# Reordering the first turns of a software-pipelined attention and expert layer: gates, key searches, a tanh, and the start of a GpSimd subtraction

**Profiler page.** The page is one execution under the profiler, slowest core; times in us unless marked ns, Lnnn a source line. Parts: engine busy times, 40 slices in busy tenths (PEclk is TensorE's granted clock), DMA queues, the critical chain, the costliest instruction groups (busy, mean ns, idle before and its releaser), DMA issues.

```text
span 1153.1 us, 48007 instructions
## 1 busy us (share of the span) xinstructions
PE 1105.1 (96%) x19164; PEld 1006.3 (87%) x19164; DVE 983.3 (85%) x4212; ACT 765.1 (66%) x2582; POOL 330.8 (29%) x151
## 2 busy tenths in 40 slices
PE   6988999999999999999999999999999999999868
PEld 4777999899999989999998989988999999999857
DVE  3589988898888889888888988888988888898882
ACT  4774777666777766677766667766668776666411
POOL 4131233323223332322333222333232233322210
PEclk9997999999999999999999999999999999999988
DMA  8053665564556566545656644646644665654590
GB/s 220 25 128 102 160 160 117 131 160 126 120 151 159 111 138 153 124 131 148 159 100 148 147 118 131 160 94 154 153 121 129 153 137 111 160 141 125 129 212 11
DMA packets 304949, 154.53 MB, mean 134 GB/s; under 512 B 282736, under 2 KB 295896, under 8 KB 296536
## 3 DMA queue, kind: packets, MB, share of 16 engines
q1 hardware_dynamic: 304727, 151.47, 54.4%
HBM read 79.62 MB, written 4.72 MB: 73 GB/s over the span
## 4 chain that ended last, share of the span: by engine, by line
PE 90%; DVE 4%; issue 2%; DMA 2%; SPq 1%; ACT 1%; DVEq 0%
PE bank L1387 19%; PE bank L1111 13%; PE bank L1090 12%; PE bank L1124 10%; PE bank L1157 9%; PE bank L1244 5%; PE bank L1165 3%; PE bank L1207 3%; PE bank L1219 3%; PE bank L1145 2%; PE bank L1181 2%; PE bank L1258 2%; PE bank L1234 1%; PE bank L1140 1%; PE bank L1223 1%
## 5 line engine op out<-in xcount | busy, mean ns | idle before, releaser
L1387 PE MATMUL bank<-ue,coef 128*128 128x256 f32 x1024 | 234.9, 384 | 1.4 <-ACT coef L449 1.4
L1387 PEld LDWEIGHTS bank<-ue,coef 128*128 128x128 f32 x1024 | 192.5, 193 | 28.3 <-ACT coef L449 1.6
L386 POOL TENSOR_TENSOR rstd<-veps,minus_half 128x1 f32<-128x1 f32 x32 | 66.1, 2067 | 445.1 <-DVE veps L865 445.1
L376 POOL TENSOR_TENSOR zll<-zl 128x2048 bf16<-128x2048 f32 x32 | 115.2, 3600 | 201.4 <-DVE r_h L843 201.3
L1111 PE MATMUL bank<-uc,hot_r 128*128 128x32 bf16 x5952 | 156.7, 177 | 13.1 <-issue 12.4
L1111 PEld LDWEIGHTS bank<-uc,hot_r 128*128 128x128 bf16 x5952 | 153.1, 96 | 18.0 <-issue 14.7
L1090 PEld LDWEIGHTS bank<-z,hot_rT 128*128 128x128 bf16 x1984 | 151.2, 96 | 14.9 <-issue 14.2
L1090 PE MATMUL bank<-z,hot_rT 128*128 128x32 bf16 x1984 | 156.4, 177 | 4.0 <-DVE picked L708 2.4
L708 DVE TENSOR_TENSOR picked<-bank,hot_c 64x256 f32<-64x256 f32 x256 | 108.1, 422 | 57.9 <-PE bank L1090 46.8
L487 ACT ACTIVATE P<-bank,smax 128x64 f32<-128x64 f32 x512 | 151.8, 350 | 6.7 <-DVE smax L736 5.7
L1090 PE MATMUL bank<-zl,hot_rT 128*128 128x32 bf16 x1984 | 155.9, 176 | 0.0
(11 more groups left out here) (162 smaller groups left out, 2161.7 us busy)
## 6 DMA issues: line engine op xcount, KB each, us to landing
hot_rT<-expert_rows SPq DMA_DIRECT2D x62, 1024.0 KB, 6.4
xt<-in_x SPq DMA_DIRECT2D x32, 128.0 KB, 2.5
out<-x1k SPq DMA_DIRECT2D x32, 128.0 KB, 2.2
ct<-in_ctx SPq DMA_DIRECT2D x32, 64.0 KB, 2.5
ue<-in_L_ffn_up_embed SPq DMA_DIRECT2D x1, 2048.0 KB, 13.3
z<-in_L_ffn_W_up SPq DMA_DIRECT2D x1, 1024.0 KB, 7.8
expert_rows<-r_h SPq DMA_DIRECT2D x64, 8.0 KB, 1.8
WupT<-expert_rows SPq DMA_DIRECT2D x1, 1024.0 KB, 4.7
```

The costliest lines, as they stand in the source:

```text
L376: nc.gpsimd.tensor_tensor(zll[:, zs, :, :], zl[:, zs, :, :], top_half(zl[:, zs, :, :]), ALU.subtract).then_inc(S["zll_ok"], 1)
L386: nc.gpsimd.tensor_tensor(rstd[:, :], veps[:, :], minus_half[:, :], ALU.pow).then_inc(S["rstd_ok"], 1)
L1387: last = mm(bG0[:, 0:DM], coef[:, c, :, :].rearrange("r h q -> r (h q)"), ue[:, c, :], start=(c == 0), stop=(c == C - 1))
```

**Timings so far.**

- median of three runs: 1151.59 us
- the profiled execution, its own time: 1154.9 us
- its span in the trace: 1153.1 us
- PE busy: 1105.1 us (96%)
- PEld (weight loads) busy: 1006.3 us (87%)
- DVE busy: 983.3 us (85%)
- ACT busy: 765.1 us (66%)
- POOL busy: 330.8 us (29%)
- mean granted TensorE clock: 0.984
- chain that ended last, by engine: PE 90%, DVE 4%
- PE waits for oT, 62 to 119 us: 4.2 us, once
- PE waits for picked, 62 to 119 us: 2.4 us, twice
- granted clock, 85 to 92 us: 0.51
- granted clock, 92 to 104.5 us: 1.00
- granted clock, 108 to 111 us: 0.50

**Task.**

```python
# cross-attention, 16 heads of 16, causal, context ctx_512
x = x + tanh(g_xattn) * xattn(layernorm(x), ctx_512)
# experts
h = silu(n @ W_up.T + b_up) @ W_down.T + b_down      # n = layernorm(x); 1024, then 128 wide
q = (h @ W_q.T) -> (2, 8 heads, 64)                  # two half queries
sim = q . keys                                       # 45 keys a half and head
scores, idx = top_k(sim, 8)                          # of each half and head
all_scores = sx[:, None] + sy[None, :]               # 8 x 8 sums a head
sc, pk = top_k(all_scores, 8)
indices = (ix * 45 + iy)[pk]                         # 8 experts a head, 64 a token
z = silu((h . down_embed[indices]) * softmax(sc))
x = x + tanh(g_ffn) * sum(z * up_embed[indices])
```

**Modification.** In turn 3 (early with a B tile) VectorE's order changes: the gates come ahead of oT, half of the top searches ahead of the second norm, the comparisons of the row sums ahead of the first row comparison, and the key numbers between the two row comparisons. In turn 2 the gates and the split do not apply, since no B tile exists. In turn 4 ScalarE computes tile 0's tanh before the copy of hT instead of after it, and GpSimd's subtraction (rest) for tile 1 waits for p_ok, the end of gates_of_slots, and not for rh_ok. No operation is added or removed.

```diff
@@ gpsimd, turn
                 if B and B.t > 0:
-                    B.wait("rh_ok")
+                    B.wait("p_ok" if B.t == 1 else "rh_ok")
                     rest(B, side)
@@ scalar, turn
+                def tanh_of_values():
+                    Ct.wait("zp_ok")
+                    nc.scalar.activation(zt[:, :], zp[:, :], ACT.Tanh, scale=0.5).then_inc(S["zt_ok"], 1)
...
                 if A:
                     exps(0)
                     exps(1)
+                if Ct and Ct.t == 0:
+                    tanh_of_values()
                 if Fw:
                     hidden()
...
-                if Ct:
-                    Ct.wait("zp_ok")
-                    nc.scalar.activation(zt[:, :], zp[:, :], ACT.Tanh, scale=0.5).then_inc(S["zt_ok"], 1)
+                if Ct and Ct.t > 0:
+                    tanh_of_values()
@@ vector, turn
+                def top_keys(half):
+                    Fw.wait(f"sim_sb{half}")
+                    for l in range(RH * half, RH * half + RH):
+                        last = nc.vector.max(top[:, l, :], sims[:, 1 - side, l, :])
+                    if half == 1:
+                        last.then_inc(S["top_v"], 1)
+
                 def best_keys():
-                    Fw.wait("sim_sb1")
-                    for l in range(2 * RH):
-                        last = nc.vector.max(top[:, l, :], sims[:, 1 - side, l, :])
-                    last.then_inc(S["top_v"], 1)
+                    top_keys(0)
+                    best_keys_and_sums()
+
+                def best_keys_and_sums():
+                    top_keys(1)
                     Fw.wait("top_v")
...
@@ vector, early
                     if B:
                         decode_picked(B)
-                    attended()
                     if B:
                         gates_of_slots()
+                    attended()
                     statistics2()
-                    norm2()
-                    best_keys()
+                    if B:
+                        top_keys(0)
+                        norm2()
+                        best_keys_and_sums()
+                    else:
+                        norm2()
+                        best_keys()
+                    best_sums(range(RH))
                     if B:
                         hot_T(0)
+                        key_numbers(Fw, 1 - side, range(2 * RH))
                         hot_T(1)
-                    best_sums(range(RH))
-                    if B:
-                        key_numbers(Fw, 1 - side, range(2 * RH))
                     else:
                         best_numbers(Fw)
```

**Effect.** Change in run time: -0.44%.

The changed kernel takes 1147.24 us (median of 14 runs, 1144.70 to 1151.91) against 1151.74 us for the kernel before (14 runs, 1150.44 to 1156.51). The ratio is 0.9956, with a 95% interval of 0.9941 to 0.9971. By that ratio it is 5.1 us less, with an interval of 3.3 to 6.8 us; the two medians are 4.5 us apart. The profiled execution took 1147.3 us, with a span of 1145.5 us.

A forecast was written before the change was run, and what follows sets the result against it. The prediction took VectorE, for which TensorE waits, to bound the first turns: 2.7, 0.9 and 3.3 us sum to 6.9, less 0.3 is 6.6, so 1151.6 - 6.6 = 1145.0 us, range 1141.5 to 1148.5.

The forecast's parts named there:

- The reorder of turn 3: VectorE, turn 3: sums' comparisons and key searches fill the 2.10 us wait; column comparison from 83.74 to about 81, gaining 2.7 us.
- the one on the scores: Gates ahead of oT and split searches delay tile 2's scores by about 0.7 us, costing nothing: not the latest input.
- The tanh: VectorE's u waited 1.32 us for the tanh behind the copy of hT; tanh first gains about 0.9 us.
- The subtraction: GpSimd's 3.60 us subtraction, started after p_ok, no longer holds VectorE's sm_in cast of 3.45 us; 3.3 us go.
- 0.3 us allowance: Taken off because the subtraction may hold VectorE a little later, at the small scalar operations of the statistics.
- TensorE's surplus: TensorE gains more at first; its lead beyond VectorE's 6.9 us is lost waiting for VectorE's products in next turn's gathers.
- The forecast's rule: What the start saves is set by VectorE, the last engine to come free there: 6.9 us, net 6.6 us.
- Its strongest rival: Hold of 3.3 us moves to later VectorE operation; tile 0's gathers start a microsecond late; 1149.5 us; within 0.3%: chance 0.13.

**Why the prediction was right, and which of its terms were wrong.**

The forecast was 1145.0 us, a gain of 6.6 us; the time is 1147.24 us, inside the range of 1141.5 to 1148.5 and 2.2 us above the forecast. The gain is 5.1 us, with an interval of 3.3 to 6.8 us, so the time alone cannot tell the forecast's sum from the measured one; the traces do.

**The main cause is VectorE's chain through the first two turns in which tile 0's experts are worked on (turns 3 and 4).** Counted from tile 0's expert numbers (r_h), the last row that the change does not touch, VectorE ends turn 4 (the residual) 4.9 to 5.3 us earlier, and TensorE's output matmuls of the next turn start 5.3 to 5.8 us earlier, depending on which of two traces of the kernel before is taken. The time fell by 5.1 us. In all eight traces these output matmuls come 23.9 to 25.0 us after the residual, while the residual itself moves by up to 6.5 us.

The rival, that TensorE's stop of 4.2 us before the output projection and its half clock behind it set the gain, holds in neither of two runs that lessen the stop. With only GpSimd's subtraction moved behind the gates, the stop fell to 0.9 us, the lead in the next turn was 1.8 to 2.3 us and the time 0.6 us lower (-0.8 to 2.1); there VectorE gained just 2.0 us, 3.3 at the cast less 1.3 at the sums (1.7 at the residual), but the clock still fell, to 0.73. With the whole change but the early tanh, the stop was 0.9 us and the clock full, TensorE entered the next turn's hidden layer 5.5 us earlier, and 2.6 us of it were left at its output matmuls, where VectorE's lead was 3.1 us; the time was 2.3 us lower (0.3 to 4.3). The half clock is not without effect, though. In the kernel before, the chain that ended last ran from VectorE's oT over TensorE's output projection of 2.07 us (0.96 at full clock) and its first 24 output matmuls of 6.05 us (5.18). TensorE came out of it 0.4 to 0.5 us behind VectorE, which waited so long for a gather, and by these positions that is what TensorE's part adds to VectorE's 4.9 to 5.3 us.

**The reorder of turn 3: 2.7 us forecast, 2.2 us measured, and the step that failed is the one on the scores.** Tile 1's comparisons of row sums and its key searches went ahead of the second row comparison, for whose input VectorE had sat idle for 2.10 us. The prediction had the gates (the softmax of the expert slots), now ahead of the attention's output oT, delay the scores by about 0.7 us and put this at nothing, since "they were not the latest input". hot_c, the column comparison, started 3.1 us earlier counted from r_h, even more than forecast. But oT came 0.6 us later from r_h, TensorE waited 0.49 us for it, and its gather and scores of turn 4 came 0.6 us later too. Now they end last: VectorE waited 0.51 us for the gather and 0.46 us for the scores, and the chain that ended last runs from oT over TensorE to the scores. At zp, the product that enters the tanh, the gain is 2.2 us.

**The tanh: 0.9 us forecast, 1.2 us measured.** The wait of u, the next product behind the tanh, fell from 1.32 to 0.16 us. Its worth depends on what stands in front of it: with the tanh put back behind the copy of hT (the hidden layer's result) in the whole change, u waited 1.69 us, because the hidden layer's matmuls stop in the middle for 1.57 us there. That stop was in all five kernels with the new order of turn 3 and in none of the three traces without it, and the prediction did not see it. With the early tanh it is off VectorE's path, which is luck: the tanh was moved for another reason.

**The subtraction: 3.3 us less a 0.3 us allowance forecast, 2.0 us measured.** The cast of sm_in did fall from 3.45 to 0.15 us. The prediction then let the subtraction run beside VectorE's next operations and feared only the small scalar ones of the statistics. It missed the addition of the row and column scores (the sums), whose two operands both lie in SBUF: it took 2.02 us instead of 0.69, until GpSimd was done. These 1.3 us, of which 0.3 was allowed, are the largest miss of the sum. With the subtraction started right behind the copy of the key numbers, 17 us earlier, beside operations that read PSUM or one operand in SBUF, the sums took 0.69 us again and only 0.15 us was lost at zp; that kernel took 6.1 us less than the one before (3.8 to 8.3).

The Trainium skill, in "SBUF — State Buffer", section "Who interferes with whom", says that a VectorE instruction with two inputs in SBUF contends with a GpSimd instruction that reads SBUF, that the shared port pair is an exclusive lock, and that issue order decides who is blocked. The trace agrees: the subtraction started first, and the sums ended 0.55 us after its 3.60 us were over.

**TensorE's surplus was lost again, as forecast, though not in one wait.** It started turn 5's hidden layer 8.1 us earlier and the output matmuls of the same turn only 6.2 us earlier. In between it waited 0.6 us for ScalarE and 0.9 us in the gathers (0.2 of it for VectorE's products, 0.7 with no cause named); the kernel before had 0.5 us of such waits there, and the rest of the 1.9 us the trace does not name. The forecast's rule, that VectorE's lead sets what stays, held to within 0.5 us.

The terms as measured make 2.2 + 1.2 + 2.0 = 5.4 us, where the prediction had 6.9 less 0.3. The errors, 0.5 us too much for the reorder, 0.3 too little for the tanh and 1.0 too much for the subtraction, only in small part cancel. Its strongest rival, a hold that only moves and a late second half of the row comparison, was in part right: the hold moved, with 1.3 of its 3.3 us. The second row comparison came 0.8 us later from r_h (11.55 us instead of 10.80), but no gather waited for it.

**What stays open.** Taken apart, the pieces gained less in their times than in their traces. With the order of turn 3 alone the output matmuls of turn 5 came 2.0 to 2.6 us earlier, and the time did not change (-1.7 to 1.4 us gained). With the order and the early tanh they came 2.8 to 3.3 us earlier, and the time was 1.4 us lower, at most 2.9. The traced executions of the two kernels with one part alone were the fastest of their twelve (1148.01 and 1147.79 us against medians of 1151.43 and 1151.62), and the first trace of the kernel before was a slow one (1154.9 against 1151.74), so a typical execution of theirs must have lost the lead later or have started otherwise than these traces show. The later turns stop now and then, and a turn is then up to 1.8 us longer: in eight traces the stretch from turn 5's output to the end lasted 1003 to 1007 us, and a second trace of the kernel before had 1004.7 where the first had 1007.3. A systematic loss is not shown, but it is not excluded either. Each kernel but the one before was traced once, so differences of half a microsecond between traces are not certain. For the whole change the lead and the time agree.

**What to carry to other kernels.**

When a slow GpSimd instruction is moved away from the VectorE operation that it holds, list what VectorE runs during its new 3.6 us, and look for the casts and the operations with two SBUF operands in that list: here the hold went to the first of them. The better place is one where VectorE reads PSUM or one operand, even if it is far from where the result is wanted. Filling a wait of one engine is worth only the distance to the next input, here the gather and the scores, 0.5 us each; and a stop of TensorE was worth little here as long as the engine that it waits for next had gained less: with the stop gone and the clock full, 5.5 us of lead on TensorE became 2.6 us one turn later. Moving an operation that one engine needs behind others (oT behind the gates, 0.6 us) can come back as a wait of the engine that was meant to gain.

**What the runs showed of the hardware that was not expected.**

- The hold seems to work in both directions. In the five kernels with the new order, hot_c (two operands in SBUF) had started about 0.25 us before GpSimd's computation of zl, kept its 0.68 us, and GpSimd's took 3.89 instead of 3.60 us. In the three other traces hot_c started 0.15 us before GpSimd's copy of the key numbers, which took 1.42 instead of 1.03 us. MAX8 was not held: sixteen took 1.80 us beside the subtraction and 1.80 us without it in the kernel before.
- TensorE stopped for 0.87 to 1.57 us between two matmuls of one accumulation, in the hidden layer of turn 4, with five recorded matmuls left to go, in every kernel with the new order, and nothing in the profile released it. Its cause is open.
- A short stop can cost more than its length. Behind one of 0.97 us in a scatter the granted clock of the stretch was 0.83, the next four matmuls took 1.44 instead of 0.96 us, and the turn was 1.8 us longer. The Trainium skill, in "TensorE: Matmul & The Clock Gate", Part 1, says that the clock's default state is the throttled one and that activity releases it. The granted clock of 0.51 from 85 to 92 us in the kernel before, with stops of 1.75 and 0.67 us that ended at 85.5 and 87.6 us, and of 1.00 in the same stretch after the change, agrees with that. The length of a stop alone does not tell the clock: behind the stop of 1.42 us in the changed kernel's hidden layer it stayed at 1.00, and behind two stops of 0.92 us before the output projection it was 0.73 in one kernel and 1.00 in another.
